# Graph attention, two layers: the adjacency is converted to 8-bit floats by the transfers that load it

## The diff under test

Loads of the adjacency are issued by GpSimd with an int32 source and an 8-bit float destination, straight into the mask buffers, of which there are four for the first four tiles and two after them. The mask is now 0 or 1, is picked with 128 columns of 8-bit floats in four quarters instead of two halves of f16 pairs, and ScalarE subtracts 1 as it evicts each quarter; the product that added a constant to all scores goes. VectorE finds blocks with an edge by a maximum over the mask read as uint32, in two halves. Result rows of layer 0 stay in `y_rows` and are read from there by layer 1's preparation; they are also stored still. Two more bounds are checked at the end of layer 0.

```diff
-        adj_st = part(ADJ, 8192, I32).rearrange("p (c b n) -> p c b n", c=4, n=P)
+        y_rows = part(ADJ, N).rearrange("p (t d) -> p t d", d=D)
-        mask_w = part(MASK, 4096).rearrange("p (u b w) -> p u b w", u=2, w=P // 4)
-        mask_h = part(MASK, 4096, F16).rearrange("p (u b w) -> p u b w", u=2, w=P // 2)
-        mask_8 = part(MASK, 4096, F8).rearrange("p (r b n) -> p r b n", r=2, n=P)
+        MASK_AT = (MASK, MASK + 2048, ADJ + 4096, ADJ + 6144)
+        mask_8 = [part(at, 2048, F8).rearrange("p (b n) -> p b n", n=P) for at in MASK_AT]
+        mask_u = [part(at, 2048, U32).rearrange("p (b w) -> p b w", w=P // 4) for at in MASK_AT]
...
-            def load_chunk(t, c):                       # SyncE
-                if c < 3:
-                    wait(sp, conv_done, t * 3 + (c - 2))
-                else:
-                    wait(sp, conv_act, t)
-                rows = adjB[bass.ds(t, 1), c, :, :, :].rearrange("o p b n -> p (o b) n")
-                sp.dma_start(adj_st[:, c, :, :], rows).then_inc(adj_in[c], 16)
...
-                    load_rows(x_midB, 1, range(3))
...
-            load_rows(x_midB, 1, (3,))
...
+            def load_chunk(t, c):                       # GpSimd
+                if t >= 4:
+                    last = t - 2 if t >= 6 else t - 4
+                    pool.wait_ge(mg_done, last * 4 + (c + 1))
+                landed = adj_early if 2 <= t < 4 else adj_in
+                pool.dma_start(mask_8[t if t < 4 else t % 2][:, c * QCH:(c + 1) * QCH, :], adjB[t, c, :, :, :]
+                               ).then_inc(landed[t % 2][c], 16)
+            pool.wait_ge(xall_in[3], 16)
+            for c in range(4):
+                load_chunk(0, c)
+            for G in range(PREP):
+                make_h(G, G % 2, 0)
+                if G < 12:
+                    load_chunk(1 + G // 4, G % 4)
+            for t in range(4, TILES):
+                for c in range(4):
+                    load_chunk(t, c)
...
-            def pick_mask(t, b, h):                     # TensorE
-                half = P // 2
-                for s in range(8):
+            def pick_mask(t, b, q):
+                mask = mask_8[t if isinstance(t, int) and t < 4 else b]
+                for s in range(4):
                     for j in range(QB):
-                        k = (h * 8 + s) * QB + j
-                        last = nc.tensor.matmul(mg_ps[j * SLOT:(j + 1) * SLOT, s * half:(s + 1) * half],
-                                                pick[:, b, k, :], mask_h[:, b, k, :],
+                        k = (q * 4 + s) * QB + j
+                        last = nc.tensor.matmul(mg_ps[j * SLOT:(j + 1) * SLOT, s * P:(s + 1) * P],
+                                                pick[:, b, k, :], mask[:, k, :],
                                                 start=True, stop=True, skip_group_check=True)
...
             def scores(t, b, q):
-                nc.tensor.matmul(dst, ones_b[:, :], negc, start=True, stop=False, skip_group_check=True)
-                nc.tensor.matmul(dst, off_i[q // 3], m_sel8[:, b, 4 * q:4 * q + 4, :].rearrange("p s n -> p (s n)"),
-                                 start=False, stop=False, skip_group_check=True)
+                nc.tensor.matmul(dst, off_i, m_sel8[:, b, 4 * q:4 * q + 4, :].rearrange("p s n -> p (s n)"),
+                                 start=True, stop=False, skip_group_check=True)
...
-            def take_mask(t, b, h):                     # ScalarE
-                nc.scalar.activation(m_sel[:, b, 8 * h:8 * h + 8, :].rearrange("p s w -> p (s w)"), mg_ps,
-                                     ACT.Copy).then_inc(m_evac, 1)
+            def take_mask(t, b, q):
+                act.sem_inc(evac_settled, 1)
+                nc.scalar.activation(m_sel8[:, b, 4 * q:4 * q + 4, :].rearrange("p s n -> p (s n)"), mg_ps,
+                                     ACT.Copy, bias=-1.0, saturate=False).then_inc(m_evac, 1)
-            def convert(t, b):
-                nc.scalar.activation(mask_8[:, b, 3 * QCH:4 * QCH, :], adj_st[:, 3, :, :], ACT.Sign, bias=-0.5, saturate=False
-                                     ).then_inc(conv_act, 1)
...
-            def convert(t, b, c):                       # VectorE
-                nc.vector.tensor_scalar(mask_8[:, b, c * QCH:(c + 1) * QCH, :], adj_st[:, c, :, :], 0.0, 0.5,
-                                        ALU.is_gt, ALU.subtract, saturate=False).then_inc(conv_done, 1)
-            def indicate(t, b):
-                nc.vector.reduce_max(ind_raw[:, :], mask_w[:, b, :, :], AX_X).then_inc(ind_max, 1)
+            def indicate(t, b, h):
+                at = slice(2 * h * QCH, (2 * h + 2) * QCH)
+                mask = mask_u[t if isinstance(t, int) and t < 4 else b]
+                nc.vector.reduce_max(ind_raw[:, at], mask[:, at, :], AX_X).then_inc(ind_max, 1)
...
-                nc.vector.scalar_tensor_tensor(y_t[:, b, :], pv_ps[:, 0:D], invs[:, bass.ds(t, 1)], x_t[:, b, :],
+                own = y_rows[:, bass.ds(t, 1), :].rearrange("p o d -> p (o d)")
+                nc.vector.scalar_tensor_tensor(own, pv_ps[:, 0:D], invs[:, bass.ds(t, 1)], x_t[:, b, :],
                                                ALU.mult, ALU.add).then_inc(y_ready, 1)
...
             def tile_step(i, b):                        # TensorE
                 if there(i, 2):
-                    pick_mask(a, b, 0)
+                    pick_mask(a, b, 2)
                     pick_keys(a, b, 1)
...
-                    pick_mask(a, b, 1)
+                    pick_mask(a, b, 3)
...
+                if there(i, 1):
+                    pick_mask(e, cb, 0)
                 if there(i, 2):
                     scores(a, b, 1)
                 if there(i, 1):
-                    pick_keys(i - 1, cb, 0)
+                    pick_keys(e, cb, 0)
+                    pick_mask(e, cb, 1)
                 if there(i, 2):
                     scores(a, b, 2)
...
             def tile_step(i, b):                        # VectorE
-                if fresh:
-                    convert(i, b, 0)
+                if within(i, EARLY + 1, TILES + 1):
+                    indicate(e, 1 - b, 1)
                 if there(i, 3):
                     maximum(c)
-                if fresh:
-                    convert(i, b, 1)
+                if within(i, EARLY + 1, TILES + 1):
+                    place(e, pre_ps)
                 if there(i, 1):
                     make_pick(e, 1 - b)
-                if fresh:
-                    convert(i, b, 2)
...
-                if fresh:
-                    indicate(i, b)
+                if within(i, EARLY, TILES):
+                    indicate(i, b, 0)
```

More of the change, by code:

```diff
@@ L14 @@
 I32 = mybir.dt.int32
+U32 = mybir.dt.uint32
 ALU = mybir.AluOpType
@@ L98, in gnn_kernel @@
         assert VS + 2 * SB * VW <= PT and END <= TOP
-        negc = part(TOP + 2048, 256, BF16)
+        ind_raw = part(TOP + 2048, NB)
+        row_max = part(TOP + 2048 + NB, NB)
         mx_b = part(TOP + 2304, P)
@@ L105, in gnn_kernel @@
         tri = part(TOP + 2688, P // 2, F16)
-        off_i = [part(at, P // 2, BF16) for at in (TOP + 2752, END + 200)]
-        bare = part(END + 264, NB)
+        off_i = part(TOP + 2752, P // 2, BF16)
         ones_b = part(TOP + 2816, P // 2, BF16)
@@ L181, in gnn_kernel @@
         mx = sb("mx", [P, STEPS], F32)
-        row_max = sb("row_max", [P, 1], F32)
+        g_row_max = sb("g_row_max", [P, 1], F32)
         neg_max = sb("neg_max", [P, 2], F32)
@@ L256, in gnn_kernel @@
         decided_redo = sem("decided_redo")
[L259 to L262, removed]
+        adj_in = [[sem(f"adj_in{b}_{c}") for c in range(4)] for b in range(2)]
+        adj_early = [[sem(f"adj_early{b}_{c}") for c in range(4)] for b in range(2)]
+        evac_settled = sem("evac_settled")
         ind_max = sem("ind_max")
@@ L457, in tile_io @@
             def tile_io(i, b):
-                if within(i, 0, TILES - 1):
-                    for c in range(4):
-                        load_chunk(i + 1, c)
                 if there(i, 1):
@@ L481, in _ @@
             load_rows(xB, 0, (1, 2, 3))
-            for c in range(4):
-                load_chunk(0, c)
             load_x(0, 0)
@@ L594, in make_h @@
                         pool.wait_ge(rstd_ready, BEFORE[mode] + k + 1)
-                pool.wait_ge(xall_in[G // 4], 16 * (mode + 1))
+                if mode == 0:
+                    pool.wait_ge(xall_in[G // 4], 16)
+                else:
+                    pool.wait_ge(y_ready, (G + 1) * NGRP)
                 wait(pool, hT_ps_ready, mode * PREP + G - 1)
@@ L601, in make_h @@
                 last.then_inc(h_pool, 1)
-            for mode in range(2):
-                for G in range(PREP):
-                    make_h(G, G % 2, mode)
+            def load_chunk(t, c):
[15 more added lines that the diff above has]
+                    load_chunk(t, c)
+            for G in range(PREP):
+                make_h(G, G % 2, 1)
             def mask(tau, m):
```

(101 more changed lines are left out.)

63 lines of the change are left out of this document (23 added, 40 removed).

## What the kernel has to compute

```python
h = relu(layernorm(x))                      # layer 0
e = (h @ Ws) @ (h @ Wt).T                   # Ws, Wt: 128 x 64
alpha = softmax(where(adj > 0, e, -9e15))
x = x + alpha @ (h @ Wc)

h = relu(layernorm(x))                      # layer 1
Wh = h @ W
e = leaky_relu((Wh @ a1)[:, None] + (Wh @ a2)[None, :], 0.2)
x = x + elu(softmax(where(adj > 0, e, -9e15)) @ Wh)
```

## The kernel as it stood

| | |
|---|---|
| median of 3 runs | 1405.4 us |
| profiled execution, span | 1402.6 us |
| TensorE busy | 1276.6 us (91%) |
| VectorE busy | 1250.6 us (89%) |
| ScalarE busy | 1024.8 us (73%) |
| GpSimd busy | 32.3 us (2%) |
| moved by DMA | 363.10 MB, 259 GB/s over the span |
| mean granted TensorE clock | 0.975 |

### Profiler output for the unedited kernel

How to read it: one execution, slowest core, us unless ns; L and a number is a source line. 1 busy time by engine, 2 the same in 40 slices (tenths; PEclk the granted TensorE clock), 3 DMA queues, 4 the chain that set the end, 5 groups by cost and what they waited for, 6 DMA issues and landing times.

```text
span 1402.6 us, 76097 instructions
## 1 busy us (share of the span) xinstructions
PE 1276.6 (91%) x31819; PEld 1131.9 (81%) x31947; DVE 1250.6 (89%) x2323; ACT 1024.8 (73%) x2036; POOL 32.3 (2%) x75
## 2 busy tenths in 40 slices
PE   5867899999999999999999999989899999999996
PEld 3656788888888888878878888877799999999995
DVE  8877799999999999989999999847899999999996
ACT  5755576767667677667676666748789999999994
POOL 2200000000000000000000000013000000000000
PEclk9979899999999999999999999999899999999998
DMA  6678899999999999999999999531134244334322
GB/s 249 248 266 287 280 345 369 370 381 368 368 391 357 377 378 366 383 380 341 382 378 361 376 374 374 223 114 55 56 108 121 81 124 123 108 94 123 117 85 72
DMA packets 104081, 363.10 MB, mean 259 GB/s; under 512 B 11520, under 2 KB 36352, under 8 KB 70144
## 3 DMA queue, kind: packets, MB, share of 16 engines
q1 hardware_dynamic: 103936, 361.02, 71.2%
HBM read 319.03 MB, written 41.94 MB: 257 GB/s over the span
## 4 chain that ended last, share of the span: by engine, by line
PE 46%; DMA 18%; DVE 16%; issue 12%; ACT 5%; SPq 1%; DVEq 1%; ACTq 0%; POOL 0%; POOLq 0%
DMA arena<-in_adjB 18%; PE ps L883 16%; PE ps L857 9%; DVE arena L1490 5%; PE ps L769 4%; DVE arena L1465 4%; PE ps L764 3%; PE ps L737 3%; DVE mx L1499 2%; ACT arena L1132 2%; PE ps L790 2%; PE ps L725 2%; PE ps L763 1%; PE ps L664 1%; SPq L434 1%
## 5 line engine op out<-in xcount | busy, mean ns | idle before, releaser
L790 PE MATMUL ps<-arena 128*128 128x129 f32 x2048 | 249.0, 280 | 0.4 <-issue 0.4
L1118 ACT ACTIVATE arena<-ps 128x512 f32<-128x512 f32 x256 | 153.2, 598 | 129.8 <-PE ps L737 129.8
L883 PE MATMUL ps<-arena 128*128 128x129 f32 x2048 | 245.1, 278 | 0.4 <-issue 0.4
L790 PEld LDWEIGHTS ps<-arena 128*128 128x128 f32 x2048 | 240.6, 196 | 0.6 <-issue 0.6
L1465 DVE TENSOR_SCALAR arena<-arena 128x2048 fp8e4<-128x2048 int32 x192 | 234.9, 1224 | 3.5 <-PE ps L752 1.5
L883 PEld LDWEIGHTS ps<-arena 128*128 128x128 f32 x2048 | 236.8, 194 | 0.5 <-issue 0.5
L1708 DVE TENSOR_SCALAR arena<-arena 128x128 f32<-128x128 f32 x768 | 202.4, 339 | 19.5 <-issue 14.3
L1112 ACT ACTIVATE arena<-ps 128x512 f16<-128x512 f32 x256 | 153.9, 601 | 52.5 <-PE ps L725 52.3
L769 PEld LDWEIGHTS ps<-arena 128*128 128x128 f16 x2048 | 137.5, 99 | 62.0 <-issue 2.2
L1499 DVE TENSOR_REDUCE mx<-ps 128x1 f32<-128x1024 f32 x128 | 155.7, 1216 | 29.9 <-PE ps L769 29.3
L737 PE MATMUL ps<-arena 128*32 128x128 f16 x8192 | 165.3, 223 | 16.5 <-issue 10.7
(11 more groups left out here) (165 smaller groups left out, 1400.4 us busy)
## 6 DMA issues: line engine op xcount, KB each, us to landing
arena<-in_adjB SPq DMA_DIRECT2D x256, 1024.0 KB, 7.3
sel_pick<-arena SPq DMA_DIRECT2D x64, 256.0 KB, 9.6
sel<-arena SPq DMA_DIRECT2D x64, 256.0 KB, 9.5
arena<-sel_pick SPq DMA_DIRECT2D x64, 256.0 KB, 3.8
arena<-sel SPq DMA_DIRECT2D x64, 256.0 KB, 2.8
arena<-in_xB SPq DMA_DIRECT2D x4, 1024.0 KB, 6.1
x_t<-in_x SPq DMA_DIRECT2D x64, 64.0 KB, 8.0
x_mid<-y_t SPq DMA_DIRECT2D x64, 64.0 KB, 8.3
```

The source lines that it names most:

```text
L790: last = nc.tensor.matmul(pv_ps, p_T[:, s * P:(s + 1) * P], v_sel[:, b, s, :], start=False, stop=(s == SB - 1), skip_group_check=True)
L883: last = nc.tensor.matmul(xv_ps[b], w_msk[:, b, s, :], x1_sel[:, b, s, 0:VW], start=False, stop=(s == SB - 1), skip_group_check=True)
```

## Measured

The edit saved 2.5% of the run time.

The changed kernel takes 1366.92 us (median of 4 runs, 1365.21 to 1368.92), beside 1406.21 us for the kernel before: a ratio of 0.9745, 95% interval 0.9705 to 0.9784, or 39 us less. The two profiled executions lie between: the one of the changed kernel spans 1366.5 us, 36.1 us less than before.

A forecast was written before the change was run, and what follows sets the result against it. Layer 0's steady tiles were held bound by nearly full transfer engines, TensorE and VectorE together. Savings of 35 us there, 5 us around layer 1's preparation and 3 us at the start gave 1405 - 43 = 1362 us, range 1305 to 1470.

The forecast's parts named there:

- The total: Whole kernel: 1405 us less 43 us gives 1362 us, with chance 0.61 for faster by over 1%.
- The saving of 0.6 us a tile in the steady stretch: Layer 0's steady tiles: a third of TensorE's waiting of at most 1.9 us goes, 0.6 us x 58, 35 us.
- TensorE's own work stays: Layer 0, each tile: losing the product of ones (0.58 us) is mostly paid back by wider mask products (0.4 us).
- Transfers as the bound that holds most of the gain back: Layer 0: already full engines still read 4 MB a tile, so only a third of TensorE's waiting goes.
- Rows kept on chip: Around layer 1's preparation: no round trip of rows saves half of TensorE's idle 10.1 us, 5 us.
- The start: Start of the kernel: eight conversions fewer and two masks more in flight save 3 us.
- The converting transfer that occupies engines longer: Layer 0 rival: 10% longer per byte adds 1.24 us a tile, about 1469 us; slower by over 1% given 0.26.

## Afterwards

### Why the prediction was right, and where its steps were not

The main cause of the saving (39 us by the first comparison, 36.1 us between the profiles) is that the conversions are gone from VectorE and ScalarE, and with them the wait for each other of transfer, conversion and TensorE. Before, every tile's adjacency went through one staging buffer: transfer (7.3 us from issue to landing in the median, up to 10.4), conversion (1.2 us on VectorE, 1.9 on ScalarE), release. ScalarE's conversion started as its chunk landed, and TensorE's next scores stood behind it: TensorE waited 30.9 us in 600, 0.67 us a tile, for the exponential that follows it. TensorE and VectorE were both busy for 94% of the time, ScalarE for 70%, and a tile took 13.04 us. With transfers that convert, straight into mask buffers, it takes 12.53 us, TensorE is busy for 117.25 of 120 us, and in the steady stretch no transfer stands in the chain of waits.

That easing this path is enough for the whole gain was shown on the kernel before, without any of the new products or orders: with half the bytes loaded and all conversions kept it took 1364.45 us (12.47 us a tile), with all bytes loaded and half of each conversion 1364.99 us (12.37 us a tile), and the full change takes 1366.92 us. The two partial kernels still load the rows from memory and are no slower, so a tile of the changed kernel, with its four mask evictions, is a little dearer than what TensorE alone would allow. But the staging buffer isn't shown to be the cause by itself. With a lighter TensorE (layer 0's products of the low halves left out) the kernel before fell to 1370.32 us in one run, with transfers and conversions as they were. And with ScalarE's conversion moved behind its first exponential, no wait for a transfer showed any more and the kernel still took 1401.35 us beside 1401.03, as TensorE then waited for an eviction behind the conversion. What the runs show is a coupling of three engines and the transfers.

Point by point:

- *The total.* Forecast were 1362 us and 43 us saved, measured 1366.92 us and 39. Between the profiles, 3.3 us of the 36.1 come before the fifth tile is finished, 25.5 us over the next 51 tiles and 7.3 us over the last eight.
- *The saving of 0.6 us a tile in the steady stretch.* It was 0.51 us (13.04 to 12.53); over 58 tiles that is 30 us where 35 were forecast. Its base was misread: 12.4 us a tile came from neighbouring tiles in a window of 30 us, where a short interval of 12.4 us stands beside a long one of 14.0, and the average over 37 intervals is 13.04. From a true 12.4 us nothing could have been saved, since the change ends at 12.53. The room for saving had been taken as TensorE's waits in that window, at most 1.9 us; by the windows TensorE was busy 561.24 of 600 us, so it waited for 0.84 us of each 13.04. After, it waits for 0.29 us of each 12.53, so nearly two thirds of a small room went, and not a third of a large one. That the term came out near was luck.
- *TensorE's own work stays.* It did: 561.24 of 600 us at 13.04 us a tile are 12.20 us of work for each, 586.28 of 600 us at 12.53 are 12.24. Both parts were larger than forecast. The product of ones that was taken away was put at 0.58 us a tile; its row before (16 products for 8 tiles, 6.2 us busy between 400 and 500 us) says 0.78. The wider mask products were put at 0.4 us more, with 19.7 ns for one; in four batches of 16 they take 25.0 ns (12.8 us for 512), where the narrow ones took 13.3, so 0.75 us more. The two parts were not run apart.
- *Transfers as the bound that holds most of the gain back.* This was wrong. Transfer engines 0.99 busy were held to be full, so that only a third of the waits could go. A DMA share of 0.99 at 370 GB/s was no ceiling: the kernel before with halved conversions moved all bytes at 392 GB/s, and the changed kernel without layer 0's products of the low halves took a tile in 11.97 us and 1324.23 us in all. What held the changed kernel at 12.53 us was TensorE's work together with the mask and value evictions that it needs, 10% of the chain of waits there.
- *Rows kept on chip, 5 us, half of TensorE's idle 10.1 us between 850 and 980 us.* The traces show 4 us. With the rows loaded from memory again in the changed kernel, the last eight tiles took 94.4 us and not 90.4, nearly all of it in the one interval in which three reloads of 1 MB run (16.8 us, not 12.8; 17.0 before); TensorE stood still for 2.8 us in it. The medians, 1368.72 and 1366.92 us, are 1.8 us apart with overlapping runs, so the size is less sure than the place. Why TensorE stands still there isn't shown.
- *The start, 3 us.* The fifth tile's reciprocal came at 177.0 us and not at 180.3, so 3.3 us; in the run with the rows reloaded, which is the same kernel up to there, it came at 175.7, so this term is known to little better than 1 us.
- *The converting transfer that occupies engines longer.* It does. In the changed kernel its queue takes 52.4% of 16 engines' span of 1366.5 us for 256 chunks, 2.80 us of all engines for each. For the plain chunk an estimate follows from two runs of the kernel before: its share of 0.992 at 13.04 us a tile and 0.714 at 12.47 us with half the bytes differ by 4.03 us a tile, so 2.0 us a chunk. The estimate is rough, since packet time isn't fixed: with half of each conversion the same bytes took 1.007 of 12.37 us a tile, 12.46 us where the kernel before has 12.94, and with that 1.8 us a chunk come out. So the converting transfer took some 1.4 to 1.6 times the packet time for the same bytes read, and it didn't hold up the tiles: a chunk lands 8.0 us after issue in the median, and no wait of the reduction that reads it shows.

That a converting load is issued by GpSimd is also what the Trainium skill says (DMA: Bandwidth & Descriptors, SWDGE vs HWDGE vs iDMA): a cast during a transfer is for the software path only. The trace agrees in so far as the 256 loads stand in the software queue, each issued in a median of 530 ns on GpSimd, where SyncE's plain ones took 333 ns. The same section of the Trainium skill warns that VectorE's two-port modes can lock GpSimd out of writing descriptors. No such hold-up is seen in this trace: between 300 and 420 us all 38 issues took 530 to 539 ns, beside VectorE's 85.43 us of work. Whether any of that work used those modes isn't shown.

What stays open: a second staging buffer in the kernel before, which would loosen the path with nothing else changed, wasn't tried. Nor was the order of the loads: SyncE issues the fourth chunk behind the third, which waits for VectorE, and so 1.5 us in the mean (up to 3.0) after ScalarE's part of the buffer is free. A fourth chunk issued when its own part is free is a far smaller change, and what it would give isn't known. How much of the 0.51 us belongs to ScalarE's conversion and how much to VectorE's wasn't told apart either.

### What to carry to other kernels

When several engines and the transfers are all 94 to 99% busy and the chain of waits passes through a single-buffered stage, look for the loop and not for the fullest resource: halve one member at a time. Here halving the loads or the conversions gave 36 to 37 us either way. Moving one member to another place tells less, as it can exchange one wait for another. Take the time per tile from first and last occurrence of an operation that runs once a tile, over dozens of tiles, not from a short window. A round trip through memory can cost where its transfers run and not where its data are used: from the last tile to the end nothing changed here, while the interval under the transfers was 4 us longer.

### What the runs showed of the hardware

- A transfer that turns int32 into 8-bit floats kept up with 4.19 MB read every 11.97 us, 350 GB/s of adjacency alone, at some 1.4 to 1.6 times the packet time of a plain one (an estimate from the shares of three runs: 2.80 us a chunk against 2.0 or 1.8).
- The DMA share can't be read as a distance from the ceiling: 0.99 went with 370 GB/s, 1.01 with 392 GB/s of the same plain transfers, and with a software and a hardware queue it was 1.03 to 1.06. The packet time of the same bytes isn't fixed either: 12.94 us a tile and 12.46.
- The queue's bytes of a converting transfer are those that it writes: 67.13 MB for 256 MiB read.
- Three plain transfers of 1 MB that ran beside TensorE's work at the end of the sweep went with a standstill of TensorE of 2.8 to 3.0 us in two kernels, for which the profile shows no cause; without them it isn't there.
